# Attention contexts moved to their rows by small transfers instead of being turned twice on TensorE

## The diff under test

Each group of four heads is copied from `ctx_t` (now two buffers, not six) by five transfers: four carry the 16 rows of a head to their place in `ctx_rows`, one carries the four rows of sums to `sums`; both have two buffers. VectorE inverts the sums in four pieces of 16x128. The inverses go to DRAM and come back spread over 16 rows each; GpSimd multiplies `ctx_rows` by them (128x1024), ScalarE takes the high part in one instruction, VectorE the low part in two. The six fills "ct" and "cb" are gone, the other ten are spread over the 64 steps, and SyncE's transfers stand in a new order.

```diff
-USES = ((3, "v", 0), (7, "ct", 0), (11, "v", 1), (15, "nm", 1), (19, "proj", 0), (23, "ct", 1), (27, "proj", 1), (31, "ct", 2),
-        (35, "nm", 0), (39, "ct", 3), (43, "proj", 2), (47, "cb", 0), (51, "cb", 1), (55, "wo", 0), (59, "wo", 1), (63, "proj", 3))
+USES = ((3, "v", 0), (11, "v", 1), (15, "nm", 1), (19, "proj", 0), (27, "proj", 1), (35, "proj", 2), (39, "nm", 0),
+        (43, "proj", 3), (51, "wo", 0), (59, "wo", 1))
-SPLIT_AT = {13: 0, 14: 1}
-LN_AT = {58: 0, 61: 1}
-NORM_AT = {6: 0, 9: 1}
-KEPT = 6
+SPLIT_AT = {11: 0, 14: 1}
+INVERT_AT = {8: 0, 10: 1, 18: 2, 22: 3}
+CTX_HIGH_AT = 37
+CTX_LOW_AT = {40: 0, 46: 1}
+LN_AT = {54: 0, 62: 1}
+NORM_AT = {5: 0, 7: 1}
+KEPT = 2
+MOVES = 5 * 16
...
+            def move(b, g):
+                sync.wait_ge(ctx_kept, b * GROUPS + g + 1)
+                wait(sync, ct_low, (b - 1) * 2)
+                for j in range(4):
+                    row = (4 * g + j) * HEAD_DIM % P
+                    sync.dma_start(ctx_rows[b % 2][row:row + HEAD_DIM, g // 2, :],
+                                   ctx_t[32 * j:32 * j + HEAD_DIM, g % KEPT, :]).then_inc(ctx_moved[g % KEPT], 16)
+                sync.dma_start(sums[b % 2][4 * g:4 * g + 4, :], ctx_t[HEAD_DIM:P:32, g % KEPT, :]).then_inc(ctx_moved[g % KEPT], 16)
+
+            def widen(b):
+                sync.wait_ge(inv_done, b * 4 + 4)
+                sync.dma_start(inv_dram, inv[:]).then_inc(inv_saved, 16)
+                sync.wait_ge(inv_saved, b * 16 + 16)
+                for c in range(CH):
+                    sync.dma_start(inv_wide[:, c, :], inv_dram[8 * c:8 * c + 8].rearrange("h (a n) -> h a n", a=1).to_broadcast([8, HEAD_DIM, SEQ])
+                                   ).then_inc(inv_landed, 16)
...
-                if kind == "ct":
-                    if i == 0:
-
-                        pe.wait_ge(ctx_kept, s * GROUPS)
-                    for g in range(GROUPS):
-                        last = nc.tensor.transpose(ps_side[:, g * P:(g + 1) * P], ctx_t[:, ((s - 1) * GROUPS + g) % KEPT, i * P:(i + 1) * P], ident[:])
-                if kind == "cb":
-                    for t in range(TILES):
-                        last = nc.tensor.transpose(ps_side[:, t * P:(t + 1) * P], ctx_tok[:, t, i * P:(i + 1) * P], ident[:])
                 if kind == "wo":
+                    pe.wait_ge(ct_low, s * 2)
...
+                wait(act, ctx_moved[g % KEPT], (b * GROUPS + g) // KEPT * MOVES)
+                nc.scalar.activation(ctx_t[:, g % KEPT, :], ps_pv[:], ACT.Copy).then_inc(ctx_kept, 1)
+
+            def context_high(s):
+                act.wait_ge(ctx_scaled, s)
+                if s > 1:
+                    act.wait_ge(side_full, used(s - 1, "wo", 1))
+                nc.scalar.activation(ct_hi[:], ctx_rows[1 - s % 2][:], ACT.Copy).then_inc(ct_high, 1)
...
-                    nc.vector.reciprocal(inv[:, i, :].rearrange("p (h a) -> p h a", a=1), rows[:, :, HEAD_DIM:HEAD_DIM + 1]).then_inc(w_part, 1)
...
-                    nc.vector.tensor_tensor(ct_lo[:, i], ps_side[:], ct_hi[:, i].bitcast(F32), ALU.subtract).then_inc(side_read, 1)
...
+            def invert(i, s):
...
+                q = slice(i * P, (i + 1) * P)
+                nc.vector.reciprocal(inv[:, q], sums[1 - s % 2][:, q]).then_inc(inv_done, 1)
+
+            def context_low(i, s):
+                dve.wait_ge(ct_high, s)
+                nc.vector.tensor_tensor(ct_lo[:, i], ctx_rows[1 - s % 2][:, i], ct_hi[:, i].bitcast(F32), ALU.subtract).then_inc(ct_low, 1)
...
+                pool.wait_ge(inv_landed, w * 32 + 32)
+                nc.gpsimd.tensor_tensor(ctx_rows[w % 2][:], ctx_rows[w % 2][:], inv_wide[:], ALU.mult).then_inc(ctx_scaled, 1)
```

More of the change, by code:

```diff
@@ L39 @@
 STEPS = 64
-USES = ((3, "v", 0), (7, "ct", 0), (11, "v", 1), (15, "nm", 1), (19, "proj", 0), (23, "ct", 1), (27, "proj", 1), (31, "ct", 2),
-        (35, "nm", 0), (39, "ct", 3), (43, "proj", 2), (47, "cb", 0), (51, "cb", 1), (55, "wo", 0), (59, "wo", 1), (63, "proj", 3))
+USES = ((3, "v", 0), (11, "v", 1), (15, "nm", 1), (19, "proj", 0), (27, "proj", 1), (35, "proj", 2), (39, "nm", 0),
+        (43, "proj", 3), (51, "wo", 0), (59, "wo", 1))
 LATE = ("proj", "wo")
-SPLIT_AT = {13: 0, 14: 1}
-LN_AT = {58: 0, 61: 1}
-NORM_AT = {6: 0, 9: 1}
-KEPT = 6
+SPLIT_AT = {11: 0, 14: 1}
[6 more added lines that the diff above has]
+MOVES = 5 * 16
 PRESENT = {"proj": (-2, 13), "v": (-1, 14), ("nm", 0): (-1, 14), ("nm", 1): (0, 15),
-           "ct": (1, 16), "cb": (1, 16), "wo": (1, 16)}
+           "wo": (1, 16)}
 FIRST, LAST = -2, BATCH
@@ L98, in wait, with attention @@
         eng.wait_ge(semaphore, count(x))
-def attention(nc, io, y1, q_parts_dram, k_parts_dram, rows_dram):
+def attention(nc, io, y1, q_parts_dram, k_parts_dram, rows_dram, inv_dram):
     with ExitStack() as ctx:
@@ L129, in attention @@
         ctx_t = sb("ctx_t", [P, KEPT, SEQ])
-        inv = sb("inv", [P, TILES, HEADS])
-        ctx_tok = sb("ctx_tok", [P, TILES, DIM])
+        ctx_rows = [sb(f"ctx_rows{i}", [P, CH, SEQ]) for i in range(2)]
+        sums = [sb(f"sums{i}", [HEADS, SEQ]) for i in range(2)]
+        inv = sb("inv", [HEADS, SEQ])
+        inv_wide = sb("inv_wide", [P, CH, SEQ])
         ct_hi = sb("ct_hi", [P, CH, SEQ], F32R)
@@ L168, in attention @@
         nm_high = sem("nm_high")
-        w_part = sem("w_part")
+        ct_low = sem("ct_low")
+        ctx_moved = [sem(f"ctx_moved{i}") for i in range(KEPT)]
+        inv_done = sem("inv_done")
+        inv_saved = sem("inv_saved")
+        inv_landed = sem("inv_landed")
+        ctx_scaled = sem("ctx_scaled")
         saved = [[sem(f"{n}{f}_saved") for f in range(CH)] for n in "qk"]
@@ L193, in attention @@
         w_raw = [probs[:, i, :].rearrange("p (c n) -> p c n", c=CH) for i in range(4)]
-        bv_cols = ctx_tok[:, 0, :].rearrange("p (c m) -> p c m", c=CH)
+        bv_cols = inv_wide[:, 0, 0:DIM].rearrange("p (c m) -> p c m", c=CH)
         block = ctx.enter_context(nc.Block())
@@ L279, in slot @@
                     sync.dma_start(x_res[:], x_view[s - 1]).then_inc(xres_in, 16)
+                    move(s - 1, GROUPS - 1)
                 if has_m(s):
-                    save(s - 1, 1, 1)
                     wait(sync, exp_full, s * STEPS)
@@ L288, in slot @@
                     sync.dma_start(y_view[s - 2], normed[:]).then_inc(y_saved, 16)
-                if has_e(s):
-                    maxima(s, e, 1)
                 if has_a(s):
@@ L294, in slot @@
                         sync.dma_start(xt[:], xt_view[s + 3]).then_inc(x_in, 16)
+                if has_e(s):
+                    maxima(s, e, 1)
+                    move(s, 0)
+                if has_a(s):
                     save(s, 0, 0)
+                if has_w(s):
+                    widen(s - 1)
+                if has_a(s):
                     save(s, 0, 1)
+                    wait(sync, exp_full, s * STEPS + STEPS // 2)
+                    load(s + 2, e, 0)
+                if has_e(s):
+                    move(s, 1)
+                if has_a(s):
+                    save(s, 1, 0)
                 if has_m(s):
@@ L299, in slot @@
                 if has_a(s):
-                    wait(sync, exp_full, s * STEPS + STEPS // 2)
-                    load(s + 2, e, 0)
-                    save(s, 1, 0)
+                    save(s, 1, 1)
+                if has_e(s):
+                    move(s, 2)
             slots(sync, slot)
@@ L438, in keep_context @@
                 act.wait_ge(pv_done, b * 16 + 4 * g + 4)
-                if g == 2 and has_w(s):
-                    act.wait_ge(side_full, used(s, "ct", 3))
-                nc.scalar.activation(ctx_t[:, (b * GROUPS + g) % KEPT, :], ps_pv[:], ACT.Copy).then_inc(ctx_kept, 1)
+                wait(act, ctx_moved[g % KEPT], (b * GROUPS + g) // KEPT * MOVES)
[5 more added lines that the diff above has]
+                nc.scalar.activation(ct_hi[:], ctx_rows[1 - s % 2][:], ACT.Copy).then_inc(ct_high, 1)
             def input_high(i, s):
@@ L465, in read @@
                                          ps_side[:].rearrange("p (t h d) -> p t h d", t=2, h=HEADS), ACT.Copy).then_inc(side_read, 1)
-                if kind == "cb":
-                    nc.scalar.activation(ct_hi[:, i], ps_side[:], ACT.Copy).then_inc(ct_high, 1)
                 if kind == "nm":
@@ L483, in slot @@
                     for kind, i in uses_at(s, u):
-                        if kind in ("proj", "v", "nm", "cb"):
+                        if kind in ("proj", "v", "nm"):
                             read(kind, i, s, e)
+                    if u == CTX_HIGH_AT and has_w(s):
+                        context_high(s)
                     if u in SPLIT_AT and has_a(s):
@@ L551, in read @@
                                                    op0=ALU.mult, op1=ALU.subtract).then_inc(side_read, 1)
+            def invert(i, s):
+                if i == 0:
+                    for r in range(KEPT):
+                        dve.wait_ge(ctx_moved[r], s * GROUPS // KEPT * MOVES)
```

(14 more changed lines are left out.)

## The computation

```python
q, k, v = (split_heads(x @ W + b) for W, b in ((Wq, bq), (Wk, bk), (Wv, bv)))   # [B, 16, 512, 16]
scores = jnp.einsum('bhqd,bhkd->bhqk', q, k) * scale + bias[None]
attn = jax.nn.softmax(scores, axis=-1)
ctx = jnp.einsum('bhqk,bhkd->bhqd', attn, v)
ctx = ctx.transpose(0, 2, 1, 3).reshape(B, S, E)
x = _layernorm(x + ctx @ Wo + bo)
x = _layernorm(x + ffn(x))
```

## Where the time went without the edit

| | before |
|---|---|
| time, median of 3 runs | 1493.67 us |
| profiled execution, time | 1505.39 us |
| profiled execution, span | 1503.6 us |
| TensorE matmul busy, whole span | 1377.8 us (92%) |
| VectorE busy, whole span | 1079.3 us (72%) |
| ScalarE busy, whole span | 835.5 us (56%) |
| VectorE busy between 510 and 810 us (sum of its groups) | 271.5 us |
| TensorE waits of a "ct" or "cb" fill for a read of `ps_side`, 510 to 810 us | 15 times, 10.5 us |
| granted TensorE clock, mean | 0.949 |

### One profiled run, no edit

One profiled execution on the slowest core, in us unless ns is written; L12 is line 12 of the kernel. 1 busy time (PEld: TensorE's weight loads), 2 busy tenths in 40 slices (PEclk: granted clock), 3 DMA queues, 4 the chain that ended last, 5 costly groups with the idle time before them and its releaser, 6 DMA issues. The chain is left out here.

```text
span 1503.6 us, 23475 instructions
## 1 busy us (share of the span) xinstructions
PE 1377.8 (92%) x8455; PEld 821.0 (55%) x8455; DVE 1079.3 (72%) x1685; ACT 835.5 (56%) x1490; POOL 166.1 (11%) x151
## 2 busy tenths in 40 slices
PE   3688999999999999999999999988399999999997
PEld 1343443444444444434444444423389999999997
DVE  3678888888888888888888888822356565656565
ACT  1137767767767777676677676755143333433341
POOL 0000000000000000000000000000032222222222
PEclk9569999999999999999999999967599999999999
DMA  6564466555645745666466447000402121212120
GB/s 139 118 113 114 99 115 115 124 109 114 130 91 127 139 101 128 112 113 131 103 116 126 96 114 139 4 30 29 143 17 85 42 84 42 84 42 84 42 84 29
DMA packets 101860, 141.54 MB, mean 94 GB/s; under 512 B 11352, under 2 KB 55912, under 8 KB 101736
## 3 DMA queue, kind: packets, MB, share of 16 engines
q1 hardware_dynamic: 101776, 140.44, 42.5%
HBM read 89.01 MB, written 50.46 MB: 93 GB/s over the span
## 5 line engine op out<-in xcount | busy, mean ns | idle before, releaser
L516 DVE TENSOR_REDUCE mx<-ps_max 128x2 f32<-128x1024 f32 x512 | 617.0, 1219 | 131.6 <-PE ps_max L353 129.7
L435 ACT ACTIVATE probs<-ps_exp 128x512 f32<-128x512 f32 x1024 | 563.4, 595 | 214.0 <-PE ps_exp L330 213.4
L330 PE MATMUL ps_exp<-qs,ks 52*128 52x512 f32 x1024 | 400.5, 468 | 22.0 <-ACT probs L435 21.8
L353 PE MATMUL ps_max<-ks,qs 50*128 50x512 f32 x1024 | 374.4, 466 | 20.4 <-DVE mx L516 11.7
L330 PEld LDWEIGHTS ps_exp<-qs,ks 52*128 52x128 f32 x1024 | 163.4, 188 | 331.5 <-ACT probs L435 294.1
L340 PE MATMUL ps_pv<-probs,vals 128*32 128x512 f32 x2048 | 280.6, 621 | 0.9 <-ACT probs L435 0.9
L871 ACT ACTIVATE act_out<-ps,b 128x512 f32<-128x512 f32 x128 | 88.1, 688 | 182.9 <-PE ps L813 182.0
L353 PEld LDWEIGHTS ps_max<-ks,qs 50*128 50x128 f32 x1024 | 149.4, 192 | 34.1 <-DVE mx L516 21.2
L831 PE MATMUL ps<-w_hi,h_hi 128*128 128x256 f32 x512 | 148.1, 289 | 1.2 <-issue 1.1
L831 PE MATMUL ps<-w_lo,h_hi 128*128 128x256 f32 x512 | 144.3, 282 | 0.0
L831 PE MATMUL ps<-w_hi,h_lo 128*128 128x256 f32 x512 | 144.1, 281 | 0.0
(11 more groups left out here) (98 smaller groups left out, 1749.4 us busy)
## 6 DMA issues: line engine op xcount, KB each, us to landing
qs<-q_parts_dram SPq DMA_DIRECT2D x192, 128.0 KB, 4.2
ks<-k_parts_dram SPq DMA_DIRECT2D x192, 128.0 KB, 6.9
q_parts_dram<-q_parts SPq DMA_DIRECT2D x64, 256.0 KB, 6.6
k_parts_dram<-k_parts SPq DMA_DIRECT2D x64, 256.0 KB, 2.0
rows_to_turn<-attn_out SPq DMA_DIRECT2D x18, 512.0 KB, 4.7
xt<-in_inputs_turned SPq DMA_DIRECT2D x16, 512.0 KB, 4.1
x_res<-in_L_attn_inputs SPq DMA_DIRECT2D x16, 512.0 KB, 3.9
attn_out<-normed SPq DMA_DIRECT2D x16, 512.0 KB, 6.0
```

The costliest lines, as they stand in the source:

```text
L330: nc.tensor.matmul(ps_exp[u % 2][:], ks[e][low:low + ROWS_EXP, c, kt * P:(kt + 1) * P], qs[e][low:low + ROWS_EXP, c, :], start=True, stop= ...
L353: last = nc.tensor.matmul(ps_max[n % 2][:, odd, :], qs[e][low:low + ROWS_MAX, c, qt * P:(qt + 1) * P], ks[e][low:low + ROWS_MAX, c, :], st ...
L435: nc.scalar.activation(probs[:, u % 8, :], ps_exp[u % 2][:], ACT.Exp).then_inc(exp_done, 1)
L516: nc.vector.tensor_reduce(mx[:, c // 4, qt, :].rearrange("p (o c) -> p o c", o=2)[:, :, c % 4:c % 4 + 1], ps_max[n % 2][:], AX_X, ALU.max) ...
```

## Expected

No engine was taken to fill the 58.9 us slot: TensorE and ScalarE hand two score buffers to and fro. Gaining 1.6 us a slot, 25 us in sixteen, less about 8 us in the last, gave 1476 us, between 1440 and 1502.

## On the chip

New time over old: 1.022, so slower.

| | before | after |
|---|---|---|
| time, median | 1495.3 us (4 runs, 1492.51 to 1503.23) | 1532.08 us (4 runs, 1523.88 to 1533.88) |
| ratio | | 1.022, 95% interval 1.0178 to 1.0263 |
| profiled execution, span | 1503.6 us | 1522.1 us |
| TensorE matmul busy | 1377.8 us (92%) | 1340.7 us (88%) |
| VectorE busy | 1079.3 us (72%) | 1083.3 us (71%) |

TensorE does less work, and the program takes 2.2% longer. The ratio is one of means and takes in two further executions of the kernel after (1526.47 and 1528.89 us); the medians alone would give 1.025. The feed-forward stage takes 430 us in both profiled executions, so the 18.5 us between them lie in attention. That is less than the 37 us between the medians: the profiled execution before, 1505.39 us, is longer than any other of that kernel, and the one after is the shortest of six.

What follows compares the result with a forecast made beforehand.

Steps and rivals of the forecast that it cites:

- SyncE has room, and the moves' deadlines lie many steps off: On SyncE's queue: the added transfers fit and the moves are not late; no cost given for them outside the last slot.
- 1.6 us a slot: Net gain forecast for each attention slot, 25 us in sixteen slots.
- the fills 1.5 us: On TensorE: gain per slot from removing six fills, three of which wait 0.71 us for VectorE's read first.
- the removed waits 0.7 us: On TensorE: added gain per slot, as two or three of the remaining fills' own waits go.
- The 0.6 us a slot that VectorE was to take back: VectorE, busy 54 us of a shorter slot, was to take back some 0.6 us of the gain.
- The inversion's price, 0.9 us: On VectorE: each of four inversions of 128 columns estimated at 6 ns a column, so 0.9 us.
- about 8 us back: In the last slot: nothing hides transfers, inversion and GpSimd's multiplication, so about 8 us of the gain is lost.
- The forecast's rival: Long inversions delay maxima, a late move holds ScalarE's copy: 1 us more a slot, tail 1515 us; slower given 0.22.

## Review

### Why the prediction was wrong

The kernel became 2.2% slower, 1532.08 us; 1476 us were forecast, at most 1502.

The main cause: the inverses come too late for ScalarE. They go to DRAM and back and then through GpSimd, 12.0 to 14.3 us from the last inversion to GpSimd's end in the 13 slots between the first and the last two. ScalarE comes to step 37, where it needs the result, 10.9 us after that inversion, and stands 1.1 to 3.35 us in each of these slots. TensorE, which needs ScalarE's exponentials, stands too, and in eight of them its clock then falls to half for 3.4 to 6.8 us. With ScalarE's step moved from 37 to 42, VectorE's two steps behind it moved along and nothing else changed, the kernel took 1493.26 us (ratio to before 0.9972), without a stand or a half-clock stretch in these slots; with ScalarE's step four sooner, it took 1601.25 us.

Point by point:

- The step that failed is an overlap. The forecast charged transfers, inversion and GpSimd's multiplication in the last slot alone, where nothing hides them, and put them at nothing in all others, because "SyncE has room, and the moves' deadlines lie many steps off." Neither room on SyncE nor the moves were the question. What has a deadline is the inverses, at the end of a chain (inversion, two trips, multiplication) that was never added up against step 37; it is 1.1 to 3.4 us too long. Two things set its start: VectorE's last inversion at step 22, and SyncE, which issues in a fixed order behind transfers that wait for other engines. With the inversion done 12 steps sooner in one instruction and the order kept, its transfer still left 12.6 us after it was done, and the kernel took 1525.31 us. With the inversions done 8 steps sooner and the trips issued ahead of the maxima it took 1497.11 us.
- The clock was not in the forecast at all. With TensorE given unread products at the same stands, which were no shorter, the kernel took 1515.5 us: some 14 to 17 us of the 37 to 39 us that the later step takes back are the clock's.
- "1.6 us a slot": right in size for 13 slots, but not in its parts, and not for sixteen. Without the stand a slot lasts 57.7 us, 1.5 us less than the 59.2 us before. The last two slots, which make no maxima, gained nothing (the first of them took 54.9 us before and with the later step, the second 63.2 and 65.4 us). The forecast gave the fills 1.5 us and the removed waits 0.7 us; put back without a reader, the six fills cost 0.9 us a slot together. The 0.7 us assumed the remaining fills eight steps apart; four of the ten stand four steps apart. The 1.5 us rested on fills that first wait 0.71 us for VectorE and were to end 0.5 us after ScalarE's release; in the kernel before, behind the fill at 590.59 us that waits so, the next score tile still waited for ScalarE, as behind one that does not wait:

```profile
591.18 0.18 PEld L330 LDWEIGHTS ps_exp<-qs,ks 52*128 52x128 f32 x1 [0.17 <-ACT probs L435]
```

- The 0.6 us a slot that VectorE was to take back did not show: with 0.54 us of inversions in place of 3.7 us the slot stays at 57.7 us. What makes up the other 0.6 us of gain was not taken apart.
- The inversion's price, 0.9 us, was right: 928 ns.
- The last sequence, "about 8 us back": from its last copy to the first product with Wo it took 13.5 us before and 20.1 us after, 6.6 us. These are the two ends, before and after:

```profile
1058.88 0.58 PE L316 MATMUL ps_side<-w_hi,ct_hi 128*128 128x256 f32 x1 [1.41 <-DVE ct_lo L537]
```

```profile
1064.95 0.33 SPq L301 DMA_DIRECT2D inv_dram<-inv  x1
...
1071.77 2.34 POOL L661 TENSOR_TENSOR ctx_rows<-ctx_rows,inv_wide 128x1024 f32<-128x1024 f32 x1 [12.35 <-DMA inv_wide<-inv_dram]
...
1076.66 0.55 PE L360 MATMUL ps_side<-w_hi,ct_hi 128*128 128x256 f32 x1 [20.16 <-DVE ct_lo L593]
```

- A cost that nobody counted: in the last slots, where no maxima are left, fills on TensorE keep its clock higher. The last slot ran at a mean clock of 0.70 before, at 0.62 in the changed kernel and at 0.66 with the later step. In the traces it lasted 64.9 to 68.0 us in the nine versions without fills there and 58.5 to 62.7 us in the four with unread ones put back. Six such fills in the last two slots alone, beside the later step, brought 1486.01 us; with one wide inversion of 128x64 in place of four as well, 1481.92 us (ratio 0.9881).
- The forecast's rival, VectorE's long inversions holding up the maxima and a late move holding ScalarE's copy, named the direction and half of the mechanism: ScalarE does wait for something late, but not for a move. It never stood for a move in the slots, and the inversions cost nothing there.

What stays open: without the stand 13 slots gain about 19 us, but the medians differ by only 4.5 us. The traces show 6.6 us of longer chain in the last sequence and 2.2 us in the last slot against it, and not the rest: each kernel has one traced execution, that of the kernel before was longer than all its others, and that with the later step was the fastest of ten.

In the slots the gain was real and forecast at nearly its size; the loss came from one wait placed a few steps too early. Even without it the kernel took 1493.26 us, 17 us more than forecast: part of that is the last two slots, the rest stays open as said.

### What to carry to other kernels

When work leaves an engine for a chain of transfers, add up the whole chain, from the last producer to the consumer, and put the consumer behind its end with some time to spare, here five steps later; a stand of the engine that feeds TensorE can cost more than its own length, through TensorE's clock. Making the producer faster brings little while the queue behind it issues in a fixed order (1525.31 us), and moving a waiting transfer up in that queue can delay what stands behind it (1505.72 us with the inverses right behind twelve loads). Before idle-looking work is taken off TensorE, see from the granted clock whether it is what keeps the clock up.

### What the runs showed of the hardware

- In the changed kernel TensorE's clock fell to half around stands of 1.55 us and more in otherwise busy slots, and not at others of 1.15 to 1.69 us; so the same kernel has slots of 58.6 and 61.1 us. Length alone does not settle it: with the one wide inversion a stand of 1.31 us had a half-clock stretch, and with its trips issued first as well one of 2.51 us had none. The Trainium skill, in "TensorE: Matmul & The Clock Gate" (Part 1), says that the activity clock gate has two settings only, half and full; the 1 us windows agree: 1.00 or 0.50, and values between them only where a window holds a change. After stands of 4.4 to 7 us (step 33) the half-clock stretches were 6.8 to 17.1 us long.
- A 32 KB write to DRAM landed in a median of 2.1 us in the changed kernel and of 8.3 us when it was issued right behind twelve 128 KB loads.
- An inversion of 16x128 took 928 ns, and one of 128x64, which holds the 8192 numbers of four such, 542 ns: spread over the partitions, 0.54 us in place of 3.7 us.
